# Zero points of the down projection: subtracted from the weights by GpSimd instead of corrected through sums on TensorE

**Profiler page.** How to read it: one execution, slowest core, us unless ns; L and a number is a source line. 1 busy time by engine, 2 the same in 40 slices (tenths; PEclk the granted TensorE clock), 3 DMA queues, 4 the chain that set the end, 5 groups by cost and what they waited for, 6 DMA issues and landing times.

```text
span 340.5 us, 7214 instructions; the slowest of 8 cores (331.2 to 340.5 us)
## 1 busy us (share of the span) xinstructions
PE 308.5 (91%) x2824; PEld 235.9 (69%) x2824; DVE 260.4 (76%) x551; ACT 221.7 (65%) x511; POOL 97.0 (28%) x135
## 2 busy tenths in 40 slices
PE   7978896698998878999999999999999999999990
PEld 2534774476775545454788888888888888888880
DVE  2779377467999957967688787888888888888765
ACT  4764332144568767213399998898888888888850
POOL 4004810156346414404303022121223131212313
PEclk9999999799999989999999999999999999999997
DMA  7989653303556481999799957378667854000003
GB/s 185 291 257 281 158 159 105 101 16 64 195 167 93 116 312 26 182 163 182 123 163 175 167 123 146 65 165 162 117 115 164 174 101 100 2 1 2 2 0 123
DMA packets 17839, 44.64 MB, mean 131 GB/s; under 512 B 2306, under 2 KB 10242, under 8 KB 15958
## 3 DMA queue, kind: packets, MB, share of 16 engines
q0 software_dynamic: 2016, 22.02, 35.4%
q1 hardware_dynamic: 15790, 22.16, 23.3%
HBM read 63.23 MB, written 2.97 MB: 194 GB/s over the span
## 4 chain that ended last, share of the span: by engine, by line
PE 63%; DMA 17%; DVE 7%; SPq 5%; POOL 3%; issue 2%; ACT 1%; POOLq 0%; ACTq 0%
PE bank L1106 29%; PE bank L1119 14%; PE bank L879 7%; DMA q_turned<-rope_stage 5%; DMA k_turned<-rope_stage 3%; PE bank L983 3%; SPq L521 2%; DMA w_in<-w_second 2%; DMA q_stack<-q_turned 2%; DMA w_in<-w_first 2%; PE bank L1127 2%; PE bank L1089 2%; DMA edge_diag<-edge 1%; PE bank L938 1%; PE bank L964 1%
## 5 line engine op out<-in xcount | busy, mean ns | idle before, releaser
L1404 DVE TENSOR_TENSOR bank<-bank,scales_in_sbuf 128x512 f32<-128x512 f32 x174 | 120.8, 698 | 28.6 <-PE bank L1106 16.9
L841 ACT ACTIVATE bank<-bank,scales_in_sbuf 128x256 f32<-128x256 f32 x316 | 128.3, 444 | 21.9 <-PE bank L1106 13.5
L1106 PE MATMUL bank<-q_stack,x_space 128*128 128x256 f16 x384 | 52.5, 273 | 0.1
L697 POOL CAST rope_stage<-k_stack 128x256 f16<-128x256 f32 x28 | 11.0, 394 | 120.6 <-PE bank L1119 101.8
L800 ACT ACTIVATE x_space<-bank 128x512 f32<-128x512 f32 (+2 forms) x48 | 24.4, 525 | 26.4 <-PE bank L967 16.8
L1106 PEld LDWEIGHTS bank<-q_stack,x_space 128*128 128x128 f16 x384 | 36.2, 98 | 6.2 <-DVE bank L1404 0.4
L1106 PE MATMUL bank<-q_stack,wq_space 128*128 128x256 f16 x256 | 36.0, 272 | 0.0
L879 PE MATMUL bank<-x_space,wq_space 128*128 128x256 f16 x192 | 28.5, 281 | 2.0 <-DVE wq_space L1187 1.9
L1229 DVE TENSOR_REDUCE chunk_max<-bank 128x32 f32<-128x512 f32 x32 | 21.3, 684 | 9.7 <-PE bank L940 9.6
L1106 PEld LDWEIGHTS bank<-q_stack,wq_space 128*128 128x128 f16 x256 | 24.2, 98 | 3.7
L1119 PE MATMUL bank<-rope_stage,x_space 128*128 128x256 f16 x192 | 25.9, 273 | 0.0
(11 more groups left out here) (128 smaller groups left out, 547.6 us busy)
## 6 DMA issues: line engine op xcount, KB each, us to landing
x_space<-w POOLq DMA_DIRECT2D x6, 1536.0 KB, 16.5
wq_space<-w POOLq DMA_DIRECT2D x4, 1536.0 KB, 12.4
w_in<-woT SPq DMA_DIRECT2D x8, 512.0 KB, 6.5
slot_space<-w POOLq DMA_DIRECT2D x2, 1536.0 KB, 11.8
kv_space<-w POOLq DMA_DIRECT2D x2, 1536.0 KB, 13.0
w_in<-w_late SPq DMA_DIRECT2D x8, 320.0 KB, 5.6
x_space<-xT SPq DMA_DIRECT2D x8, 256.0 KB, 5.5
w_in<-w_second SPq DMA_DIRECT2D x8, 256.0 KB, 6.6
```

Of the source, the lines that this page charges most:

```text
L697: nc.gpsimd.tensor_copy(hs[0][i % HALVES], hidden[i % 2]).then_inc(h_hi, 1)
L841: last = nc.scalar.activation(part, part, ACT.Copy, scale=by[:, half:half + 1])
L1106: last = nc.tensor.matmul(halves[chain(i)][:, half, :], weights(i)[:, half * HID + g * P:half * HID + (g + 1) * P], x1s[a][:, g, :], start ...
L1404: nc.vector.tensor_tensor(halves[b], halves[b], over_tokens(by), ALU.mult).then_inc(dve_took, 1)
```

**Timings so far.**

| | before |
|---|---|
| time, median of 3 runs | 342.76 us (342.53 to 344.74) |
| time of the profiled execution | 342.49 us |
| its span, slowest core | 340.5 us |
| PE busy | 308.5 us (91%) |
| DVE busy | 260.4 us (76%) |
| ACT busy | 221.7 us (65%) |
| POOL busy | 97.0 us (28%) |

**Reference program.**

```python
H, I, G = (1024, 3584, 128)
down_w = jax.random.randint(ks[7], (I, H), 0, 16, dtype=jnp.int32)
down_z = jax.random.randint(ks[8], (I // G, H), 0, 16, dtype=jnp.int32)
down_s = jax.random.uniform(ks[9], (I // G, H), dtype=jnp.float32) * 0.01

def dequantize(imatrix, scales, zeros, group_size, out_dtype):
    rs = jnp.repeat(scales, group_size, axis=0)
    rz = jnp.repeat(zeros, group_size, axis=0)
    return ((imatrix.astype(rs.dtype) - rz.astype(rs.dtype)) * rs).astype(out_dtype)
...
gate = jax.nn.silu(jnp.dot(x, gate_proj))
up = jnp.dot(x, up_proj)
return jnp.dot(gate * up, down_proj)
```

**Patch.** The sums of the hidden activations, their splitting, the table `szd` and the last product with it are taken out. The zero points of down come in as rows: a DMA of GpSimd's queue spreads the two rows of a pair of tiles over 128 partitions, int32 to fp16, with a ring of four. GpSimd subtracts them in place from the down weights, `CLEARED_AHEAD` = 3 tiles ahead of the hidden tile that it halves. The last fp32 matmuls against the identity become transposes. The model of times has the new work in it (`CLEAR_TAKES` = 24, in passes of one matmul), so the order of the links and pairs is made anew.

```diff
-PASSES = {"link": 4, "down": 4, "zero": 2, "sum": 2, "group_sums": 16}
+PASSES = {"link": 4, "down": 4, "zero": 2, "group_sums": 16}
...
-            free[engine] = end
+            free[engine] = end + (CLEAR_TAKES if kind == "halves" else 0)
...
+            def load_zeros(k):
+
+                if k >= Z_RING:
+                    pool.wait_ge(cleared, 2 * (k - Z_RING) + 2)
+                else:
+                    pool.wait_ge(wo_lo_dve, KT // 2)
+                    pool.wait_ge(wo_lo_pool, KT // 2)
+                rows = d["z_down"][2 * k:2 * k + 2, :].rearrange("i n -> (i n)").unsqueeze(0).broadcast_to([P, 2 * HID])
+                pool.dma_start(z_rows[k % Z_RING], rows).then_inc(z_in[k % Z_RING], 16)
+
+            def clear_zeros(i):
+
+                k = i // 2
+                pool.wait_ge(slot_in[k % PAIRS], 16 * (k // PAIRS + 1))
+                pool.wait_ge(z_in[k % Z_RING], 16 * (k // Z_RING + 1))
+                down = down_weights(i)
+                nc.gpsimd.tensor_tensor(down, down, z_rows[k % Z_RING][:, i % 2 * HID:(i % 2 + 1) * HID], ALU.subtract).then_inc(cleared, 1)
...
                     for k in range(1, FIRST_PAIRS):
                         load_weights(k)
+                    for k in range(2):
+                        load_zeros(k)
...
-            for k in range(FIRST_PAIRS, PAIRS):
+            for k in range(2, Z_RING):
+                load_weights(k + 1)
+                load_zeros(k)
+            for k in range(Z_RING + 1, PAIRS):
                 load_weights(k)
+            for i in range(CLEARED_AHEAD):
+                clear_zeros(i)
...
             for i in range(IT):
                 done = (i - HALVES - 2) // 2
+                if i % 2 == 0 and i // 2 + Z_RING < IT // 2:
+                    load_zeros(i // 2 + Z_RING)
                 if i % 2 == 0 and done >= 0 and done + PAIRS < IT // 2:
                     load_weights(done + PAIRS)
                 halve_hidden(i)
+                if i + CLEARED_AHEAD < IT:
+                    clear_zeros(i + CLEARED_AHEAD)
...
+                pe.wait_ge(h_lo, i + 1)
+                pe.wait_ge(cleared, i + 1)
                 for half in range(2):
                     n = 2 * pair + half
...
-            def sum_hidden(i):
-
-                pe.wait_ge(h_lo, i + 1)
-                for a in range(2):
-                    last = nc.tensor.matmul(bank[SUM_BANK][0:DOWN_ROWS, 0:T], minus_ones(i, DOWN_ROWS), hs[a][i % HALVES],
-                                            start=(i == 0 and a == 0), stop=(i == IT - 1 and a == 1), skip_group_check=True)
-                if i == IT - 1:
-                    last.then_inc(sums_done, 1)
...
-                            nc.tensor.matmul(to[:, at:at + P], acc[:, n, t * P:(t + 1) * P], ident32[:, :],
-                                             start=(pair == pairs[0] and n % 2 == 0), stop=False, skip_group_check=True)
-                pe.wait_ge(sums_set, 2)
-                for t in range(TILES):
-                    to = final_bank(h, t)
-                    nc.tensor.matmul(to[:, :], sums[0:DOWN_ROWS, t * P:(t + 1) * P], szd[0:DOWN_ROWS, h * 512:(h + 1) * 512],
-                                     start=False, stop=True, skip_group_check=True).then_inc(final_done, 1)
+                            last = nc.tensor.transpose(to[:, at:at + P], acc[:, n, t * P:(t + 1) * P], ident32[:, :])
+                        if pair == pairs[-1]:
+                            last.then_inc(final_done, 1)
```

More of the change, by code:

```diff
@@ L60 @@
 COPIES = (0, 32, 64)
-GU_ROWS, DOWN_ROWS = COPIES[2] + GROUPS, COPIES[2] + IT
-GU_SZ, DOWN_SZ = GROUPS * 2 * INNER // P, IT * HID // P
+GU_ROWS = COPIES[2] + GROUPS
+SZ = GROUPS * 2 * INNER // P
 X_RING = 4
@@ L72 @@
 FIRST_PAIRS = 3
+Z_RING = 4
+CLEARED_AHEAD = 3
 C_IDENT, C_CAUSAL_Q, C_CAUSAL_K, C_MASK, C_DIAG, C_ONES = np.cumsum([0, P, 2 * P, SLOT, 2 * P, 2 * SLOT]).tolist()
-C16 = C_ONES + DOWN_ROWS + IT - 1
+C16 = C_ONES + GU_ROWS + GROUPS - 1
 def host_constants(half):
@@ L108, in host_constants @@
     for at in COPIES:
-        c16[:, C_ONES + IT - 1 + at] = -1.0
+        c16[:, C_ONES + GROUPS - 1 + at] = -1.0
     c32 = np.zeros((P, 2 * N_CHUNKS), np.float32)
@@ L172 @@
 PAIR_ORDER = (0, 1, 3, 2)
-PASSES = {"link": 4, "down": 4, "zero": 2, "sum": 2, "group_sums": 16}
+PASSES = {"link": 4, "down": 4, "zero": 2, "group_sums": 16}
 SEEN, FREED = 2.1, 0.45
 SCALED = {"dve": 6.4, "act": 7.4}
-SILU_TAKES, HIDDEN_TAKES, HALVES_TAKE, SUMS_TAKE = 3.5, 3.85, 10.5, {"act": 6.9, "dve": 3.85}
+SILU_TAKES, HIDDEN_TAKES, HALVES_TAKE, CLEAR_TAKES, SUMS_TAKE = 3.5, 3.85, 10.5, 24.0, {"act": 6.9, "dve": 3.85}
 LEAST_RATIO, LEAST_SCALE = 2.0 ** -40, 1e-30
@@ L195, in feed_forward_order @@
     queued, links, pairs = [], [0] * IT, [[] for _ in range(IT)]
-    zeroed, summed, grouped = 0, 0, False
+    zeroed, grouped = 0, False
     def starts(kind, i, which, ready):
@@ L248, in ready_fills @@
                 continue
-            if ("halves", i) in usable and summed == i:
-                found.append((usable[("halves", i)], 2, i, ("sum", i, 0)))
             for n, pair in enumerate(PAIR_ORDER):
-                if summed <= i or pair in pairs[i]:
+                if ("halves", i) not in usable or pair in pairs[i]:
                     continue
@@ L273, in feed_forward_order @@
             zeroed += 1
-        elif kind == "sum":
-            summed += 1
-            continue
         elif kind == "down":
@@ L323, in layer @@
         wo_stage = [w_in[:, s * HID:(s + 1) * HID] for s in range(WO_RING)]
+        z_rows = [w_in[:, s * HID:(s + 1) * HID].bitcast(F16) for s in range(Z_RING)]
         qs = q_stack[:, :].rearrange("p (h n) -> p h n", h=HEADS)
@@ L370, in layer @@
         GU_SCALES = IT * 2 * GROUPS
-        szd = sb("szd", [P, HID], F16)
         sums_hi = sb("sums_hi", [P, T], F16)
@@ L378, in layer @@
         PAIRS = len(pair_slots)
-        SZ = GU_SZ + DOWN_SZ
         z_flat, s_flat = (view(slot_space, 2 * a * SZ, SZ, F32) for a in range(2))
@@ L401, in minus_ones @@
         def minus_ones(g, rows):
-            at = C_ONES + IT - 1 - g
+            at = C_ONES + GROUPS - 1 - g
             return c16[:, at:at + rows]
@@ L427, in layer @@
         sz_out, sz_copied = sem("sz_out"), sem("sz_copied")
+        z_in, cleared = [sem(f"z_in{s}") for s in range(Z_RING)], sem("cleared")
         wo_loaded = [sem(f"wo_loaded{s}") for s in range(WO_RING)]
@@ L432, in layer @@
         turned, x1_hi, x1_lo = sem("turned"), sem("x1_hi"), sem("x1_lo")
-        sums_done, sums_hi_done, sums_hi_set, sums_set = sem("sums_done"), sem("sums_hi_done"), sem("sums_hi_set"), sem("sums_set")
+        sums_done, sums_hi_set, sums_set = sem("sums_done"), sem("sums_hi_set"), sem("sums_set")
         slot_in = [sem(f"slot_in{s}") for s in range(PAIRS)]
@@ L448, in layer, with weights, down_weights @@
         by_out = lambda table: table[:, GU_SCALES:SCALES].rearrange("p (i n) -> p i n", i=IT)
+        def weights(i):
+            return pair_slots[i // 2 % PAIRS][:, (i % 2) * slot_w:(i % 2 + 1) * slot_w]
+        def down_weights(i):
+            return weights(i)[:, 2 * HID:3 * HID]
         def filled(*fill):
@@ L475, in turned_beside @@
             return projected_beside(g - 1) if g else []
-        def sz_parts(which):
-            return which[:, 0:GU_SZ], which[:, GU_SZ:SZ]
         def flat(table):
@@ L524, in load_sz @@
             def load_sz():
[L525 to L528, removed]
+                sp.dma_start(z_flat, flat(d["z_gu"]).bitcast(F32)).then_inc(sz_in, 16)
+                sp.dma_start(s_flat, flat(d["s_gu"])).then_inc(sz_in, 16)
             def send_sz():
@@ L533, in send_sz @@
                 for a in range(2):
[L534 to L537, removed]
+                    sp.dma_start(flat(d["sz_gu"][a]), sz_flat[a]).then_inc(sz_out, 16)
+                sp.wait_ge(sz_zeroed, 1)
+                sp.wait_ge(sz_out, 32)
                 for copy, a in enumerate((0, 0, 1)):
-                    for name, to, rows in (("sz_gu", sz, GROUPS), ("sz_down", szd, IT)):
-                        sp.dma_start(to[COPIES[copy]:COPIES[copy] + rows, :], d[name][a]).then_inc(sz_copied, 16)
+                    sp.dma_start(sz[COPIES[copy]:COPIES[copy] + GROUPS, :], d["sz_gu"][a]).then_inc(sz_copied, 16)
             def load_wo(kt):
@@ L644, in _ @@
             nc.gpsimd.memset(sz[0:GU_ROWS, :].bitcast(F32), 0.0).then_inc(sz_zeroed, 1)
-            nc.gpsimd.memset(szd[0:DOWN_ROWS, :].bitcast(F32), 0.0).then_inc(sz_zeroed, 1)
             nc.gpsimd.memset(power[:, :], -0.5).then_inc(pool_set, 1)
@@ L665, in _ @@
                 if g == KV_HEADS - 2:
-                    pool.wait_ge(sz_out, 64)
+                    pool.wait_ge(sz_out, 32)
                     load_weights(0)
@@ L719, in cast_z @@
             def cast_z():
-                act.wait_ge(sz_in, 64)
+                act.wait_ge(sz_in, 32)
                 copy(z_flat, z_flat.bitcast(I32), scale=S_SCALE).then_inc(z_cast, 1)
```

(35 more changed lines are left out.)

**Outcome.** The edit cost 2.9% of the run time.

The changed kernel took 352.18 us (median of 4 runs, 350.82 to 353.97) against 342.64 us: a ratio of 1.029, with a 95% interval of 1.025 to 1.034. It is slower by 2.9%.

A forecast was written before the change was run, and what follows sets the result against it. TensorE was taken to bound the kernel where the change acts, busy without a gap from 190 to 240 us. Sum: 342.8 - 6.0 (matmuls) - 1.0 (end) + 2.0 (ACT, DVE, GpSimd waits) = 337.8 us, range 332.5 to 348 us.

The forecast's parts named there:

- The matmuls that go: In TensorE's stream, 56 matmuls of the hidden sums are taken out at 0.108 us each, a gain of 6.0 us.
- The end: After the last tile, DVE's split-sum wait (1.2 us), subtraction (0.4 us) and last products go; 1.0 us counted on the path.
- The 2 us taken off for ACT and DVE: Gain cut by 2 us: shorter tiles bring ACT and DVE near 90% and over; busier GpSimd brings waits at feed-forward start.
- The subtraction off the path: On GpSimd, about 2.3 us per 1024 columns, 3.4 us per 4.9 us tile with halving; off the path while nothing waits.
- The step that failed: On the DMA queue, 14 row loads add about 2.9 us each; share 0.99 until about 204 us, but 0.70 has room later.
- The price: In the DMA queue, zero rows add a third to its 22.02 MB, about 2.9 us for each of 14 loads.
- The way to the other side: Fifth row load lands near 216 to 219 us, GpSimd delays seventh hidden tile about 10 us, DVE scaling slows; 348 us.

**Why the prediction was wrong.**

**What happened.** The change made the kernel 2.9% slower, 342.6 to 352.2 us, because the zero rows overload the DMA engines. A pair of weight tiles and the two rows that go with it, spread over 128 partitions, took 12.8 us of the 16 engines (9.6 us the weights' packets, 3.2 us the rows'), and TensorE needs a pair every 11.1 us. The DMA share stayed at 1.0 from 140 to 280 us, the weights and rows came late, and the feed-forward part grew to 174.9 us where the same work without row loads and subtractions took 154.9 us. With all 14 loads made, but none of the later rows waited for, the kernel still took 350.1 us; with the loads stopped after four pairs and every subtraction left in, 331.1 us. In neither of these two does GpSimd wait for a later row; they differ in ten row loads and in the buffers that these go to. The share counts the time that packets took, so these runs do not tell whether the engines themselves or the memory that they read is the limit.

**The matmuls that go: right.** 56 matmuls at 0.108 us were to give 6.0 us; the feed-forward part without row loads became 6.3 us shorter.

**The end: right in kind, half in size.** I counted 1.0 us for the split sums and the last products; the tail went from 13.1 to 11.1 us. In the trace of the kernel before, DVE's last accumulator (at 328.7 us) stood behind both the wait for ACT's split sums and the subtraction, 1.6 us together, and the last products came on top.

**Not foreseen: the start.** The feed-forward part began 3.7 us earlier in the run without rows, 2.9 us earlier in the changed kernel (means of 8 cores, one execution each; the seven kernels with the change lie between 157.6 and 160.1 us, against 162.4). The difference is already there at the last score matmul of attention, 124.8 us before and 121.6 us after. The change takes seven small DMAs and a part of the scaling work out of that stage; which of them counts was not tried.

**The 2 us taken off for ACT and DVE: not needed.** In the run without row loads TensorE was busy 119.86 of 120 us from 160 to 280 us, with ACT busy 106 of them.

**The subtraction off the path: right.** 2.3 us was expected for one, 2.1 us measured. GpSimd was to be 70% busy, for a tile of 4.9 us; a tile takes 161.2 / 28 = 5.8 us before and 5.5 us in the kernels without a loss, and in the run with the rows of four pairs GpSimd was busy 62% of 160 to 280 us and cost 0.3 us of the feed-forward part. DVE's scaling took 698 ns before and after, so GpSimd did not slow it, though the prediction's way to 348 us had it slowed a little. The Trainium skill, GPSIMD Engine Reference, "Key points", says that the two share SBUF interfaces and contend when DVE runs a 2-port mode or has two SBUF inputs; DVE's scaling takes its tensor from PSUM, and the trace agrees that nothing is lost.

**The step that failed: the 14 row loads stand in the sum at nothing, because "the DMA share of 0.70 has room later".** The room was judged by a share and not by the pace. A pair of weights took 8.6 us of the engines and TensorE 161.2 / 14 = 11.5 us for it, so the 2.9 us that the prediction itself gave a row load used up all the room, and were more than the 11.1 us that the faster TensorE leaves. So the stream could never make up for the rush at the start, where the share was 0.99 already. Measured were 12.8 us against 11.1, and 20.0 us more in the feed-forward part.

The price was too low as well, by less. It was a third of a pair of weights, which is right for the bytes, written and read. A load added 4.1 us to the queue and not 2.9, 57 us in all and not 41: the rows' own packets took 3.2 us, and the packets of a pair of weights took 9.6 us in place of 8.7. As an estimate by a page's figure: the Trainium skill, HBM Reference, "Specifications (TRN2)", gives about 358 GB/s for a core when both cores of a domain read; the 3.15 MB of int32 of a pair then take 8.8 us, and the trace has 8.7 without row loads and 9.6 with them. By the same figure the 1.05 MB that a row load reads, the same 8 KB 128 times, would take 2.9 us; its packets took 3.2 us, and the measurement decides.

**The way to the other side: the event was right, the mechanism was not.** The prediction named it: the fifth row load lands at 216 to 219 us and stops GpSimd for some 10 us, 348 us. It landed at 219.1 us and stopped GpSimd for 15.7 us. But I had it as one wait in a kernel with room behind it. With that wait removed and the traffic kept, the time fell by only 2.1 us and the feed-forward part by 0.7 us; with the loads in a better order and a ring of seven, both fell by 5.0 us. The late row was the first sign of an overload; with the wait removed, TensorE still stood for weights as late as 285 us. For that reason the time passed the upper end of the range.

**What fell is this load of rows, not the idea.** With the zero points turned to fp16 once and their rows spread by SyncE's queue, the same subtraction on GpSimd took 332.2 us, 3.1% faster than before. The Trainium skill, DMA: Bandwidth & Descriptors, "Issuing engines are not separate DMA queues", says that DMAs of all issuing engines run on the same 16 engines, and the trace of that run agrees: its DMA share is still 1.00. What changed is the engine time: the packets of a load took 2.0 us and not 3.2, those of a pair of weights 9.0 us and not 9.6, together about 11 us, no more than TensorE needs for a pair. The rows also no longer stood in line with the weights; the runs do not part the two.

**What to carry to other kernels.**

Before traffic is added beside a stream, set the engine time of all loads of one step against the time that the compute takes for it, with the compute already as fast as the change will make it: 8.6 us of 11.5 looked like room, 12.8 of 11.1 was a loss of 20 us. Price a load by the bytes that it reads and by a load of its own kind where there is one, and allow for the loads beside it taking longer (here 9.6 us in place of 8.7). When a trace shows one long wait for a DMA, ask whether the DMA share fell afterwards; if it did not, taking that wait away may only move it to the next load.

**What the runs showed of the hardware.**

- A load that spreads int32 rows over 128 partitions with conversion to fp16 took 3.2 us of the 16 engines by its own packets for 0.52 MB written, and 2.0 us for half of that: halving the bytes took away 38%, so by these two points some 0.8 us do not go by bytes (an estimate from two points). The same 0.52 MB from an fp16 source, with half the bytes read, took 2.0 us by SyncE's queue. In bytes read from memory a broadcast counted in full: 14.7 MB more for 14 loads of 8 KB spread 128 times.
- The packets of a pair of weights (1.57 MB written, 3.15 MB read) took 8.6 to 8.7 us of the 16 engines without row loads and 9.6 us in the changed kernel (slowest cores), where the DMA share of 160 to 280 us was 1.02 in place of 0.76 to 0.80.
- The moved bytes at a DMA share of 1.0 depend on the kind of load: 159 to 171 GB/s from 210 to 280 us with the converting rows, 172 GB/s in a stretch with the weights' loads alone, 187 to 197 GB/s with the fp16 rows.
- After a hole of 7.75 us in its work TensorE's granted clock was 0.50 (1.2 GHz) from 224 to 228 us, and 19 matmuls ran there in place of 39.
- GpSimd's fp16 subtraction of 1024 columns took 2.1 us; DVE's scaling took 698 ns in the kernel with it and in the one without.
